# Softmax pass of a graph kernel: gathered rows of 128 floats in a ring of their own, logits made on VectorE

## The diff under test

The table's rows, the projection weights and the edge weights lose the four logit columns, and what made these in the setup is gone. Gathers write a ring `rows` of 7 groups; VectorE adds the projection from PSUM to it into `x`, multiplies the finished rows by the attention vector into `by_attn`, and reduces each head to a logit in `keys` (now two buffers). ScalarE's `gather_keys` is gone. Indices are given 22 groups ahead, `make_x` works at 13, and other stages move with it. Buffers that only the earlier phases use are freed before this pass.

```diff
-    SH, FH = SC * HEADS, F + HEADS
+    SH, FH = SC * HEADS, F
...
-        slot, x = sb("slot", [P, B, J], I32), sb("x", [P, B, J, FH])
+        slot, rows, x = sb("slot", [P, B, J], I32), sb("rows", [P, SC, J, FH]), sb("x", [P, B, J, FH])
...
-        keys = sb("keys", [P, J, HEADS, SC])
+        keys, by_attn = sb("keys", [P, 2, J, HEADS, SC]), sb("by_attn", [P, J, F])
...
             def gather(i, s):
                 pool.wait_ge(idx_ready, i * B + s + 1)
+                pool.wait_ge(x_made, i * B + s + 1 + B - SC)
                 pool.nop(nofuse=True)
                 for j in range(J):
-                    pool.indirect_dma_start(x[:, s, j, :], None, t["proj"],
+                    pool.indirect_dma_start(rows[:, s % SC, j, :], None, t["proj"],
...
             def give_indices(i, s):
-                act.wait_ge(summed, i * B + s + 1)
+                act.wait_ge(x_made, i * B + s + 1)
...
-            narrow_only(act, S, t, before, [(13, give_indices), (13, copy_attributes), (10, gather_keys), (8, exps), (8, copy_weights)])
+            narrow_only(act, S, t, before, [(22, give_indices), (15, copy_attributes), (9, exps), (8, copy_weights)])
...
             def project(i, s):
-                pe.wait_ge(x_made, n + 2)
+                pe.wait_ge(x_made, n + B)
...
-            narrow_only(pe, S, t, before, [(9, turn_line), (0, sums), (10, turn_keys), (14, turn_attributes), (12, project),
-                                           (9, turn_start), (8, turn_weights)])
+            narrow_only(pe, S, t, before, [(11, turn_line), (0, sums), (12, turn_keys), (16, turn_attributes), (14, project),
+                                           (10, turn_start), (8, turn_weights)])
...
             def make_x(i, s):
                 v.wait_ge(gathered[s % SC], i * (32 * J) + 16 * J * (s // SC) + 16 * J)
+                v.wait_ge(summed, n + 1)
                 for h in range(2):
-                    half = x[:, s, h::2, :]
-                    make = v.tensor_tensor(half, ps_x[h][:, 0:2 * FH].rearrange("p (q f) -> p q f", q=2), half, ALU.add)
+                    make = v.tensor_tensor(x[:, s, h::2, :], ps_x[h][:, 0:2 * FH].rearrange("p (q f) -> p q f", q=2),
+                                           rows[:, s % SC, h::2, :], ALU.add)
                 make.then_inc(x_made, 1)
+                v.wait_ge(x_made, n + 1 + B)
+                v.tensor_tensor(by_attn[:, :, :], x[:, s, :, :], bcast(t["attn"][:, :], 1, J), ALU.mult).then_inc(keyed, 1)
+                v.wait_ge(keyed, n * 2 + 1)
+                v.tensor_reduce(keys[:, q, :, :, g], by_attn[:, :, :].rearrange("p j (h d) -> p j h d", d=HD), AX_X, ALU.add).then_inc(keyed, 1)
...
-            narrow_only(v, S, t, before, [(9, make_line), (8, differ), (11, make_x), (10, scan_up), (0, rescale), (1, weigh), (0, add)])
+            narrow_only(v, S, t, before, [(11, make_line), (9, differ), (13, make_x), (12, scan_up), (0, rescale), (1, weigh), (0, add)])
...
-        "proj": dram("proj", (S.NR, F + HEADS)),
+        "proj": dram("proj", (S.NR, F)),
```

More of the change, by code:

```diff
@@ L528 @@
 WEIGHTS = {
-    "msg_wT": F, "ih_wT": 3 * F, "hh_wT": 3 * F, "gcn_wT": F, "bases": BASES * F, "node_wT": F + HEADS, "edge_wT": 2 * F, "edge_w": F + HEADS, "out_wT": F,
-    "gate_b": 4 * F, "gcn_b": F, "gcn_gamma": F, "gcn_beta": F, "proj_b": F + HEADS, "attn": F, "out_b": F,
+    "msg_wT": F, "ih_wT": 3 * F, "hh_wT": 3 * F, "gcn_wT": F, "bases": BASES * F, "node_wT": F, "edge_wT": 2 * F, "edge_w": F, "out_wT": F,
+    "gate_b": 4 * F, "gcn_b": F, "gcn_gamma": F, "gcn_beta": F, "proj_b": F, "attn": F, "out_b": F,
     "out_gamma": F, "out_beta": F, "embed_b": F, "ones": 1,
 }
+EARLY = ("msg_wT", "ih_wT", "hh_wT", "gcn_wT", "bases", "gate_b", "gcn_b", "gcn_gamma", "gcn_beta", "embed_b", "ones")
 def weights_phase(nc, S, a, t):
@@ L550, in weights_phase @@
         loaded, turned, taken, step = sem("loaded"), sem("turned"), sem("taken"), sem("step")
-        by_head, spot, by_head_made = sb("by_head", [P, HEADS]), sb("spot", [P, F]), sem("by_head_made")
-        ps_head = c.enter_context(nc.psum_tensor("w_ps_head", [P, 512], F32))
         block = c.enter_context(nc.Block())
@@ L583, in _ @@
             pe.transpose(ps[m % 2][:, 0:P], edge_nat[:, :, :].rearrange("p h f -> p (h f)"), t["ident"][:, :]).then_inc(turned, 1)
[L584 to L587, removed]
         @block.vector
@@ L592, in _ @@
             link = Link(v, step)
[L593 to L598, removed]
             for m, (_, _, to, q) in enumerate(square):
@@ L608, in _ @@
             link(v.tensor_copy(t["edge_w"][:, 0:F], ps[m % 2][:, 0:P]), False)
-            v.wait_ge(turned, m + 2)
-            link(v.tensor_copy(t["node_wT"][:, F:F + HEADS], ps_head[:, 0:HEADS]), False)
-            link(v.tensor_copy(t["edge_w"][:, F:F + HEADS], ps_head[:, HEADS:2 * HEADS]), False)
             link(v.tensor_copy(t["gate_b"][:, 3 * F:4 * F], bias2[:, 2 * F:3 * F]), False)
@@ L1356, in relation_norm_phase @@
         blocks.close()
-        product_block(nc, S, t, "proj", res, mean, var, t["node_wT"], F + HEADS, t["proj_b"], t["proj"], t["H3"])
+        product_block(nc, S, t, "proj", res, mean, var, t["node_wT"], F, t["proj_b"], t["proj"], t["H3"])
 def relation_phase(nc, S, t):
@@ L1544, in wide_logit_phase @@
         slot = sb("slot", [P, U, J], I32)
-        rows = sb("rows", [P, U, J, F + HEADS])
+        rows = sb("rows", [P, U, J, F])
         at_in, atT = sb("at_in", [P, 2, J * ED]), sb("atT", [P, J * ED])
@@ L1938, in load_breaks @@
             def load_breaks(i, s):
-                if s % SC == 0:
+                if s % SC == SC - 3:
                     k = s // SC
@@ L1942, in load_breaks @@
                     for h in range(HEADS):
-                        sp.dma_start(breaks[h * SC:(h + 1) * SC, k, 0:GE], t["breaks"][ds(i * B + s, SC), :]).then_inc(breaks_in[k], 16)
+                        sp.dma_start(breaks[h * SC:(h + 1) * SC, k, 0:GE], t["breaks"][ds(i * B + k * SC, SC), :]).then_inc(breaks_in[k], 16)
             def load_attributes(i, s):
@@ L2055, in turn_keys @@
                     n, k = i * 2 + s // SC, s // SC
-                    pe.wait_ge(keyed, n + 1)
+                    pe.wait_ge(keyed, (i * B + s) * 2 + 2)
                     pe.wait_ge(differed, n + 2)
@@ L2059, in turn_keys @@
                         mm = pe.transpose(ps_keys[0:SH, :].rearrange("q (p j) -> q j p", j=J)[:, j, :],
-                                          keys[:, j, :, :].rearrange("p h g -> p (h g)"), t["ident"][:, :])
+                                          keys[:, k, j, :, :].rearrange("p h g -> p (h g)"), t["ident"][:, :])
                     mm.then_inc(keys_turned, 1)
@@ L2122, in before @@
                 v.sem_inc(added, B)
-                v.sem_inc(x_made, 2)
+                v.sem_inc(x_made, B)
                 v.sem_inc(differed, 2)
@@ L2336, in build_program @@
         t["dst_rel"] = sb("dst_rel", [P, S.NGP * J])
-        t["hi"], t["lo"] = sb("hi", [P, S.NGP * J], BF16), sb("lo", [P, S.NGP * J], BF16)
         t["base"] = sb("base_row", [1, S.NB * P], I32)
         t["wide"] = sb("wide", [1, 1], I32)
-        t["deg_src"] = sb("deg_src", [P, S.NT])
-        t["dinv_in"] = sb("dinv_in", [P, S.NTP])
-        t["dinv_src"] = sb("dinv_src", [P, S.NTP])
         t["relation"] = sb("relation", [P, 3 * BASES], BF16)
@@ L2346, in build_program @@
         for n, w in WEIGHTS.items():
-            t[n] = sb(n, [P, w])
+            if n not in EARLY:
+                t[n] = sb(n, [P, w])
+        early = c.enter_context(ExitStack())
+        own = lambda n, s, d=F32: early.enter_context(nc.sbuf_tensor(n, s, d))
+        t["hi"], t["lo"] = own("hi", [P, S.NGP * J], BF16), own("lo", [P, S.NGP * J], BF16)
+        t["deg_src"] = own("deg_src", [P, S.NT])
+        t["dinv_in"] = own("dinv_in", [P, S.NTP])
+        t["dinv_src"] = own("dinv_src", [P, S.NTP])
+        for n in EARLY:
+            t[n] = own(n, [P, WEIGHTS[n]])
         setup_phase(nc, S, a["src"], a["dst"], a["edge_type_9"], a["edge_type_50"], t)
@@ L2357, in build_program @@
         relation_norm_phase(nc, S, t)
+        early.close()
         with nc.sbuf_tensor("sums_b", [P, 2, S.NR], F32) as t["big"]:
```

## The computation

```python
x = jnp.concatenate([nfeats[src], efeats], axis=1)          # 128 + 64
x_proj = (x @ W_proj_w.T + W_proj_b).reshape(-1, H, D)      # H = 4 heads, D = 32
e = jnp.sum(x_proj * attn_vec, axis=-1)                     # logits
emax = jax.ops.segment_max(e, dst, num_segments=N)
ex = jnp.exp(e - emax[dst])
denom = jax.ops.segment_sum(ex, dst, num_segments=N)
alpha = ex / denom[dst]
m = (x_proj * alpha[:, :, None]).reshape(-1, H * D)
h_neigh = jax.ops.segment_sum(m, dst, num_segments=N)
h = jax.nn.relu((h_neigh + nfeats) @ W_out_w.T + W_out_b)
```

## The kernel as it stood

| | us |
|---|---|
| time, median of 3 | 10379.29 |
| the profiled execution's own time | 10377.9 |
| its span in the profile | 10376.2 |
| starts of the first and last gather of this pass | 7890.1 and 9875.1 |
| busy in 500 us of this pass (9000 to 9500): TensorE, VectorE, ScalarE, GpSimd | 442.31, 280.81, 79.19, 378.12 |
| granted clock of TensorE there | 0.51 |
| busy in 20 us behind the gathers (9880 to 9900): TensorE, VectorE | 15.20, 12.47 |
| mean of one gather in the first, second and this pass, ns | 1008, 966, 944 |

### Its profile

One profiled execution on the slowest core, in us unless ns is written; L12 is line 12 of the kernel. 1 busy time (PEld: TensorE's weight loads), 2 busy tenths in 40 slices (PEclk: granted clock), 3 DMA queues, 4 the chain that ended last, 5 costly groups with the idle time before them and its releaser, 6 DMA issues. The chain is left out here.

```text
span 10376.2 us, 155890 instructions
## 1 busy us (share of the span) xinstructions
PE 7780.6 (75%) x36696; PEld 5846.2 (56%) x36696; DVE 5130.8 (49%) x12311; ACT 1903.4 (18%) x5050; POOL 7010.3 (68%) x6298
## 2 busy tenths in 40 slices
PE   0577777776888888888888888888214888888841
PEld 0466666663444444467777777777113666666631
DVE  3445455456777777732222222222423555555556
ACT  1011111111222222222222222222011111111110
POOL 0677777775777777768888888888303777777700
PEclk6555555555555555577777777777555555555555
DMA  3422222222222222244444444444432333333311
GB/s 113 158 65 66 65 68 65 65 65 62 76 80 77 76 80 77 78 65 55 56 56 56 56 55 56 55 56 56 105 95 62 82 82 82 82 82 82 82 44 36
DMA packets 827588, 745.40 MB, mean 72 GB/s; under 512 B 136613, under 2 KB 722957, under 8 KB 827516
## 3 DMA queue, kind: packets, MB, share of 16 engines
q0 software_dynamic: 376576, 415.18, 22.1%
q1 hardware_dynamic: 388028, 278.79, 8.9%
q10 hardware_dynamic: 62912, 50.63, 1.5%
HBM read 518.76 MB, written 225.30 MB: 72 GB/s over the span
## 5 line engine op out<-in xcount | busy, mean ns | idle before, releaser
L1425 POOL DMA_INDIRECT scat<-msg_out,msg_idx x1568 | 2419.0, 1543 | 492.5 <-issue 410.6
L1973 POOL DMA_INDIRECT soft_x<-proj,soft_slot x1568 | 1480.7, 944 | 1037.6 <-ACT soft_slot L1994 597.3
L713 POOL DMA_INDIRECT L_rows<-H,L_slot x1568 | 1580.9, 1008 | 760.4 <-issue 437.3
L973 POOL DMA_INDIRECT L_rows<-H,L_slot x1568 | 1514.6, 966 | 496.8 <-issue 477.3
L1517 PE MATMUL msg_ps_msg<-msg_hb,msg_lhs 128*128 128x128 f32 x6272 | 1599.9, 435 | 1.7 <-DVE msg_lhs L1490 1.7
L1517 PEld LDWEIGHTS msg_ps_msg<-msg_hb,msg_lhs 128*128 128x128 f32 x6272 | 1492.9, 328 | 188.7 <-issue 186.7
L1490 DVE SCALAR_TENSOR_TENSOR msg_lhs<-msg_dst_sp,msg_node,msg_ps_c 128x512 f32<-128x512 f32 x784 | 551.0, 744 | 2043.6 <-ACT msg_dst_sp L1445 2041.9
L852 PE MATMUL L_sum<-L_onehot,L_rows 128*128 128x64 f32 x3136 | 699.6, 397 | 516.1 <-DMA L_rows<-H,L_slot 513.6
L852 PEld LDWEIGHTS L_sum<-L_onehot,L_rows 128*128 128x128 f32 x3136 | 637.1, 301 | 603.3 <-issue 421.5
L1177 PE MATMUL L_sum<-L_onehot,L_rows 128*128 128x64 f32 x3136 | 764.4, 425 | 202.6 <-DMA L_rows<-H,L_slot 200.6
L1177 PEld LDWEIGHTS L_sum<-L_onehot,L_rows 128*128 128x128 f32 x3136 | 698.1, 328 | 384.5 <-issue 378.0
(11 more groups left out here) (366 smaller groups left out, 11271.3 us busy)
## 6 DMA issues: line engine op xcount, KB each, us to landing
L_rows<-H,L_slot POOLq DMA_INDIRECT x3136, 2.5
msg_hb<-HB SPq DMA_DIRECT2D x392, 128.0 KB
soft_at_in<-in_edge_attr_dram SPq DMA_DIRECT2D x391, 128.0 KB
scat<-L_zeros SPq DMA_DIRECT2D x64, 408.0 KB, 5.6
rel_parts<-scat SPq DMA_DIRECT2D x200, 128.0 KB, 2.6
HB<-L_prod ACTq DMA_DIRECT2D x49, 512.0 KB, 2.9
scat<-msg_out,msg_idx POOLq DMA_INDIRECT x1568, 3.3
soft_x<-proj,soft_slot POOLq DMA_INDIRECT x1568
```

Of the source, the lines that this page charges most:

```text
L713: pool.indirect_dma_start(rows[:, k, j, :], None, t["H0"], bass.IndirectOffsetOnAxis(ap=slot[:, k, j:j + 1], axis=0)).then_inc(gathered[k] ...
L973: pool.indirect_dma_start(rows[:, k, j, :], None, t["H1"], bass.IndirectOffsetOnAxis(ap=slot[:, k, j:j + 1], axis=0)).then_inc(gathered[k] ...
L1425: pool.indirect_dma_start(t["scat"][j], bass.IndirectOffsetOnAxis(ap=idx[:, k, j:j + 1], axis=0), out[:, k, j, :], None, compute_op=ALU.ad ...
L1973: pool.indirect_dma_start(x[:, s, j, :], None, t["proj"], bass.IndirectOffsetOnAxis(ap=slot[:, s, j:j + 1], axis=0)).then_inc(gathered[s % ...
```

## Timing with the edit

Run time went up by 0.75%.

The changed kernel takes 10457.05 us (median of 8, 10452.84 to 10462.11) against 10378.37 us before (median of 8): ratio 1.0075, 95% interval 1.0064 to 1.0086. It is slower by 79 us. The profiled execution took 10465.45 us, its span is 10463.7 us, 87.5 us over the span before; the traces divide these 87.5 us.

The account below looks back on a forecast made before the run. The prediction took GpSimd's gathers to set the softmax pass's pace, 4.99 us a group. From 10379 us it took 21 net off (27 off, 6 on) and added 35 for held-up calls: about 10393 us, within 10350 to 10462.

Parts of the forecast that it names:

- tail of 10440 to 10470 us: Softmax pass: a hit on gathers in each group (82 us on), or VectorE and TensorE, tied by one projection buffer, passing 4.99 us.
- The start, 27 us off: Softmax pass's start: GpSimd's 28.12 us idle gap after the first group's gathers goes, as indices come 22 groups ahead; 27 us saved.
- The tail, 6 us on: Softmax pass's end: rows read 13 groups ahead, not 11, leave two more groups of about 3 us after the last gather.
- Held-up calls, 35 us on: Softmax pass: VectorE's product, both operands in SBUF, lengthens GpSimd's gather calls by 90 ns a group over 392 groups; 35 us.
- It fits, barely.: VectorE in the softmax pass: new product and reduction, with waits 1.5 us a group, fit into 1.9 us idle.
- Ahead of the pass, nothing forecast: Phases before the softmax pass: only the softmax pass was to change its rhythm, so the sum had no term here.
- Rows of 512 B, nothing: Gathers of the softmax pass: rows of 512 B instead of 528 B save nothing, the longer row's call already taking 944 ns.

## Afterwards

### Why the prediction was right and where its sum was not

Slower was forecast as likeliest, 10393 us with a range up to 10462 us; 10457 us is near its upper edge. **The main cause of the outcome is the new product by the attention vector on VectorE: with the product left out the pass, from the clearing of the sums to the last addition, took 2023.0 us, against 2069.9 us changed and 2018.6 us before.** It does harm in two ways. It holds up GpSimd's gather calls, which took 1551.8 us in all instead of 1480.7 us. And it makes VectorE and TensorE, coupled group by group, slower than the gathers were: with three of four gathers taken out of the changed kernel the pass still took 2051.8 us. That second limit alone would cost 33 of the 51 us lost in the pass. The first covers the 51 us as well: along GpSimd's chain the calls took 71 us more, its idle time was 27 us less, and the stretch behind the last gather was 7 us longer. The two lie over each other and don't add.

That the time fell inside the range is in part luck. With 71 us for the held-up calls in place of 35 the sum gives 10429 us, and 10429.1 us is what the changed kernel took with the weight tiles and their setup code as before. The other 28 us come from ahead of the pass, where the prediction put nothing. Its tail of 10440 to 10470 us, for a hit in each group or for VectorE and TensorE tied, is where the time fell, but the pass alone would not have brought it there.

- **The start, 27 us off.** Right. The gap of 28.12 us in GpSimd's gathers went, and its idle time from the first gather to the last fell by 26.8 us. The first addition came only 14.6 us sooner after the clearing.
- **The tail, 6 us on.** From the start of the last gather to the last addition it took 44.0 us, before 37.0: 7 us. This was right.
- **Held-up calls, 35 us on.** This is the term of the sum that failed, by its size: it measured 71 us. The prediction took 90 ns a group from a mean of another pass, and reckoned that VectorE starts when rows land, so that the product falls at the same point of GpSimd's cycle each time. In the changed kernel VectorE waits for landed rows only 3.8 us in 1000 us, not 387.5, and the product held up 190 calls, 54 us in all, up to 0.50 us each. The other 18 us are held up by the backward scan, an old operation that held up 2 calls before and 53 now; the sum had no term of its own for it. In the kernel before, where GpSimd does set the pace, the product alone made the time 1.0100 of what it was with the attention vector in SBUF and 1.0019 with it in PSUM, a pass of 2116.1 against 2044.9 us. In the changed kernel the same swap gave back only 17 us (2069.9 to 2052.4 us), because the other limit lies just beneath.
- **"It fits, barely."** This step failed too. It set VectorE's 1.5 us of new work a group against 1.9 us of idle time a group, an average. VectorE's work is not even: one step in seven has two scans and more, 7.7 us long in all in the run with one gather of four. The new 1.4 us come on top in that step too, and TensorE stands still for 1.54 and 1.69 us there. TensorE's waits for VectorE went from 107.6 to 157.0 us in 1000 us. The prediction did name this tie, by the one buffer of projections, but only as a tail. Between the first and the last addition this limit alone is 48.5 of 65.9 us (1979.2 us without three of four gathers, 1996.6 us with them, 1930.7 us before). How much of it the one buffer makes was not tested.
- **Ahead of the pass, nothing forecast.** The trace shows 30.3 us there, and with the weight tiles and their setup code as before the kernel took 10429.1 us, 1.0051 of the kernel before instead of 1.0075, with the pass starting at 7885.7 us. Moving the tiles of the earlier phases (1.0009, interval 0.9999 to 1.0019) and the table's size in HBM (1.0077) are not the reason. Why narrower weight tiles, or less setup code, make the load of x 5 us and the second pass 9 to 24 us longer stays open.
- **Rows of 512 B, nothing.** The median call took 944 ns for 528 B and for 512 B: right.

The Trainium skill, page "SBUF — State Buffer", section "Who interferes with whom", says that a VectorE instruction with two SBUF inputs contends with a GpSimd instruction that reads SBUF, and that one with at most one SBUF input doesn't, outside some modes. The traces agree: in the changed kernel 190 calls were held up by the product with the attention vector in SBUF; with it in PSUM none was, though 103 and 89 products in the two such runs lay across a call's start in the same way.

### What to carry to other kernels

Idle time of an engine is to be compared with new work step by step, not on average: where two engines hand over to each other with one buffer, a burst on one can be lost on the other, and the mean shares (85% and 81% in the run with one gather of four) hide it. Add up the busy and idle time of the engine taken for the pace, from its first to its last instruction of the pass: here that gave the whole 51 us, and did not show the second limit. When two limits lie close, test each by taking the other away (gathers thinned out, an operand moved), since undoing one alone gives back only the distance to the next. And on a path paced by GpSimd's gathers, keep one operand of VectorE's operations in PSUM: in the kernel before this was 71 us of the pass.

### What the runs showed of the hardware

- A gather's call is held up by a VectorE operation with two SBUF operands only if that operation started before the call and still runs some time into it. Read from the records of the changed kernel: of the products that ended over 0.2 us after a call's start and began more than 0.05 us before it, all 167 held it up, by the time from the call's start to the product's end less 0.127 us. The five that began within 0.05 us before the call's start held up none, and neither did those that began after it. So a call can be lengthened by up to 0.50 us or not at all, by where in the rhythm the operation falls.
- The backward scan (28 partitions, both operands in SBUF) does the same, by its overlap less 0.185 us. In the kernel before 2 of its 56 executions held up a call, since it ended about 0.1 us into a call; with a product in PSUM added, the rhythm moved and it held up 35 (26 us in all), in the changed kernel 53 (18 us). An operation can lie harmless and begin to cost when something else moves.
- A reduction with its one operand in SBUF held up no call, though 55 of 392 in the changed kernel began over 0.05 us before a call and ended over 0.2 us into it.
- The size of a gathered row, 512 or 528 B, makes no difference to the call: the median is 944 ns for both.
